# A graph layer on one core: one gather tile of four halves goes row by row through SP and ScalarE, and VectorE's turn is put in another order

## What was changed

- One tile of four halves is no longer gathered by GpSimd. The units 1 to 24 are taken in pairs; in the second half of the first unit of a pair GpSimd gathers 12 tiles and not 13 (from the second pair on, 11 times), and it leaves out the very last tile too. The 128 node numbers of such a tile are loaded into one partition; SP (80) and ScalarE (48, four in each of twelve turns) read them into registers and issue one DMA per row of 384 bytes into `row_sb`. A pair later SP copies `row_sb` into the place in `g_sb`.
- VectorE's turn has another order, and the selections of a turn stand in groups of (3, 3), (3, 4), (3, 4) and (3, 2), where they stood in (3, 3), (3, 3), (3, 3) and (4, 3).
- The loops of SP, ScalarE, VectorE and GpSimd run over pairs of units; TensorE's program is the same.

```diff
@@ -42,7 +42,15 @@
 KP = P
 assert AGGW >= N + WIN and KS <= P and 0 < REST <= HALF and TILES - UNITS * UNIT * BLOCK <= HTILES - PMAX
 PICKS = PMAX * TILE
-PICKS_LATE = 3
+PICK_PARTS = [(3, 3), (3, 4), (3, 4), (3, 2)]
+
+PAIR = 2
+ROW_SLOTS = [(0, 16), (16, 28), (28, 36), (36, 48), (48, 56), (56, 72), (72, 80)]
+ROW_TURNS = {4 + i: (80 + 4 * i, 84 + 4 * i) for i in range(PAIR * UNIT - 4)}
+ROW_J = HTILES - PMAX - 1
+ROW_LAST = TILES - 1 - UNITS * UNIT * BLOCK
+ROW_TILES = [(2 * u + 1) * HTILES + ROW_J for u in range(3, UNITS, PAIR)] + [TILES - 1]
+assert UNITS % PAIR == 1 and max(b for _, b in ROW_TURNS.values()) == TILE and HTILES - PMAX - ROW_J == 1
 
 
 def peg_before(u, k):
...
@@ -225,9 +236,40 @@
             each = max(0, min(BLOCK, HTILES - PEG[k] - q * BLOCK))
             first = BLOCK if k == 0 else each
             if known(u) and u == UNITS:
-                each_last = max(0, min(BLOCK, TILES - (UNITS * UNIT + s) * BLOCK))
+                each_last = max(0, min(BLOCK, TILES - 1 - (UNITS * UNIT + s) * BLOCK))
                 return 16 * (first + each * (UNITS - 1) + each_last)
             return 16 * first + 16 * each * u
+
+        def unit_of(at):
+            return PAIR * at[0] + 1 + at[1]
+
+        def last_slot(eng, at):
+
+            v, a = at
+            if a == 0 and not known(v):
+                eng.wait_ge(row_copied, 16 * v)
+            else:
+                eng.wait_ge(gathered[UNIT - 1], 16 * v + 16 * (2 + a))
+
+        def rows_free(eng, v):
+
+            eng.wait_ge(row_idx_in, 16 * v + 16)
+            eng.nop(nofuse=True)
+            if known(v):
+                eng.wait_ge(h_out, 32 * len(CHUNKS))
+            else:
+                eng.wait_ge(row_copied, 16 * v)
+            eng.nop(nofuse=True)
+
+        def row_numbers(engine, part):
+            return nc.values_load_multi_w_load_instructions(
+                row_idx[0:1, part[0]:part[1]], engines=[engine], min_val=0, max_val=N - 1,
+                skip_runtime_bounds_check_because="node numbers of the edge list are below N")[1]
+
+        def row_gathers(eng, part, rows):
+
+            for p, r in zip(range(*part), rows):
+                eng.dma_start(row_sb[p:p + 1, :], h_dram[bass.ds(r, 1), :]).then_inc(rows_in, 16)
 
         def flag_on(eng):
             eng.wait_ge(flag_ready, 1)
@@ -271,10 +313,28 @@
                     last_tiles = src_rows[bass.ds(h * HTILES + HTILES - PMAX, PMAX), :]
                     sp.dma_start(srcb[k][:, :], last_tiles.rearrange("t e -> (t e)").unsqueeze(0)
                                  .broadcast_to([NP, PICKS])).then_inc(srcb_in[k], 16)
+                if parts[0] is not None:
+                    row_gathers(sp, parts[0], row_numbers(mybir.EngineType.SP, parts[0]))
                 for q in range(HALF):
-                    wait_count(sp, gathered[HALF * k + q], landed(u - 1, HALF * k + q))
+                    if at is not None and HALF * k + q == UNIT - 1:
+                        last_slot(sp, at)
+                    else:
+                        wait_count(sp, gathered[HALF * k + q], landed(u - 1, HALF * k + q))
                     sp.nop(nofuse=True)
                 sp.dma_start(idx_sb[k][:, :], src[h]).then_inc(idx_in[k], 16)
+                if first is not None:
+                    rows_free(sp, first)
+                if parts[1] is not None:
+                    row_gathers(sp, parts[1], row_numbers(mybir.EngineType.SP, parts[1]))
+
+            def deliver(v, k, j):
+
+                u = PAIR * v + 1
+                sp.wait_ge(rows_in, 16 * TILE * v)
+                sp.nop(nofuse=True)
+                sp.wait_ge(msg_done, HALF * (2 * u + k - 1))
+                sp.nop(nofuse=True)
+                sp.dma_start(g_sb[k][:, j, :], row_sb[:, :]).then_inc(row_copied, 16)
 
             def transpose(u, k):
 
@@ -302,15 +362,27 @@
             for k in range(2):
                 transpose(k, 1 - k)
                 load_half(1, k)
-            with sp.Fori(1, UNITS - 1) as u:
+
+            def pair(v):
+                u = unit_of((v, 0))
                 transpose(u, 1)
-                load_half(u + 1, 0)
+                if not known(v):
+                    deliver(v, 1, ROW_J)
+                sp.dma_start(row_idx[:, :], row_src[:, bass.ds(TILE * v, TILE)]).then_inc(row_idx_in, 16)
+                load_half(u + 1, 0, (v, 0), (None, ROW_SLOTS[0]), first=v)
                 transpose(u + 1, 0)
-                load_half(u + 1, 1)
-            transpose(UNITS - 1, 1)
-            load_half(UNITS, 0)
-            load_attr(UNITS, 1)
-            transpose(UNITS, 0)
+                load_half(u + 1, 1, (v, 0), ROW_SLOTS[1:3])
+                transpose(u + 1, 1)
+                load_half(u + 2, 0, (v, 1), ROW_SLOTS[3:5])
+                transpose(u + 2, 0)
+                load_half(u + 2, 1, (v, 1), ROW_SLOTS[5:7])
+
+            pair(0)
+            with sp.Fori(1, UNITS // PAIR) as v:
+                pair(v)
+            deliver(UNITS // PAIR, 0, ROW_LAST)
+            sp.wait_ge(srcb_in[1], 16 * (UNITS + 1))
+            sp.wait_ge(idx_in[1], 16 * (UNITS + 1))
             flag = flag_on(sp)
             sp.wait_ge(fin_done, NC)
             sp.dma_start(out[(NC - 1) * NP:NC * NP, :], fin_sb[:, :]).then_inc(row_io, 16)
@@ -365,10 +437,15 @@
             pool.wait_ge(h_out, 32 * len(CHUNKS))
             gather(0, 0, HTILES)
             gather(0, 1, HTILES - PEG[1])
-            with pool.Fori(1, UNITS) as u:
+            with pool.Fori(1, 1 + PAIR) as u:
                 gather(u, 0, HTILES - PEG[0])
                 gather(u, 1, HTILES - PEG[1])
-            gather(UNITS, 0, TILES - UNITS * UNIT * BLOCK)
+            with pool.Fori(1 + PAIR, UNITS, PAIR) as u:
+                gather(u, 0, HTILES - PEG[0])
+                gather(u, 1, HTILES - PEG[1] - 1)
+                gather(u + 1, 0, HTILES - PEG[0])
+                gather(u + 1, 1, HTILES - PEG[1])
+            gather(UNITS, 0, TILES - UNITS * UNIT * BLOCK - 1)
             with pool.If(flag_on(pool) > 0):
                 pool.wait_ge(msg_done, BLOCKS)
 
@@ -439,11 +516,13 @@
                 a.copy(hT_v[:, 4 * i:4 * i + n, :],
                        ps_g[i % 2][0:D, 0:n * NP].rearrange("p (c n) -> p c n", c=n)).then_inc(node_sb, 1)
 
-            def turn(u, s, last=False):
+            def turn(u, s, last=False, part=None):
 
 
                 k, q = s // HALF, s % HALF
                 early = known(u) and u == 0 and s < HALF
+                if part is not None:
+                    rows = row_numbers(mybir.EngineType.Activation, part)
                 if early:
                     node_evacuate(2 * s)
                 relu(u, s)
@@ -457,6 +536,8 @@
                     own_copy(u - 1)
                 if s == STORE_S and not (known(u) and u == 0):
                     store(u - 1)
+                if part is not None:
+                    row_gathers(act, part, rows)
 
             for k in range(2):
                 attr_hi(0, k)
@@ -472,9 +553,17 @@
                 turn(0, s)
             act.wait_ge(node_sb, NODE_TASKS)
             act.wait_ge(own_rows, 1)
-            with act.Fori(1, UNITS) as u:
-                for s in range(UNIT):
-                    turn(u, s)
+
+            def pair(v):
+                u = unit_of((v, 0))
+                for i in range(PAIR * UNIT):
+                    if i == min(ROW_TURNS):
+                        rows_free(act, v)
+                    turn(u + i // UNIT, i % UNIT, part=ROW_TURNS.get(i))
+
+            pair(0)
+            with act.Fori(1, UNITS // PAIR) as v:
+                pair(v)
             for s in range(REST):
                 turn(UNITS, s, last=True)
             own_copy(NC - 1)
@@ -741,17 +830,21 @@
                 if q == 0 and part == 0:
                     wait_count(dve, peg_done, peg_before(u - 1, k) + PEG[k])
                 cols = slice((PMAX - PEG[k]) * TILE, PICKS)
-                c0, c1 = NC * q // HALF, NC * (q + 1) // HALF
-                mid = c1 - PICKS_LATE
-                for c in range(mid, c1) if part else range(c0, mid):
+                c0 = sum(map(sum, PICK_PARTS[:q])) + (PICK_PARTS[q][0] if part else 0)
+                for c in range(c0, c0 + PICK_PARTS[q][part]):
                     last = v.tensor_scalar(pick[k][:, c, cols], srcx[k][:, cols], float(c), None, ALU.is_equal)
                 if q == HALF - 1 and part:
                     last.then_inc(pick_done, 1)
 
-            def message(u, s):
+            def message(u, s, pos=None):
                 b, k, q = UNIT * u + s, s // HALF, s % HALF
                 dve.wait_ge(l2_done, b + 1)
-                dve.wait_ge(gathered[s], landed(u, s))
+                if pos is not None and s == UNIT - 1:
+                    last_slot(dve, pos)
+                else:
+                    dve.wait_ge(gathered[s], landed(u, s))
+                if known(u) and u == UNITS and s == ROW_LAST // BLOCK:
```

(68 more changed lines are left out.)

## What the kernel has to compute

```python
def _layernorm(x, axis=-1, eps=1e-05):
    m = jnp.mean(x, axis=axis, keepdims=True)
    v = jnp.var(x, axis=axis, keepdims=True)
    return (x - m) / jnp.sqrt(v + eps)

# x (3125, 96), src and dst (103125,) sorted by dst, edge_attr_17 (103125, 17)
h = jnp.maximum(_layernorm(x, axis=-1), 0.0)
def layer(x, edge_index, edge_attr, W1, b1, W2, b2, Ws, bs, Wn, bn):
    src, dst = (edge_index[0], edge_index[1])
    h = jax.nn.relu(edge_attr @ W1.T + b1)          # (E, 96)
    w = h @ W2.T + b2                               # (E, 96)
    msg = w * x[src]
    agg = jax.ops.segment_sum(msg, dst, num_segments=x.shape[0])
    return jax.nn.relu(x @ Ws.T + bs + agg @ Wn.T + bn)
return x + layer(h, ...)
```

## Baseline

| | value |
|---|---|
| median of three runs | 876.32 us (875.13 to 878.38) |
| time of the profiled execution | 867.51 us |
| its span | 865.6 us |
| busy: TensorE | 786.8 us (91%) |
| busy: TensorE's weight loads | 713.2 us (82%) |
| busy: GpSimd | 643.8 us (74%) |
| busy: VectorE | 568.9 us (66%) |
| busy: ScalarE | 228.8 us (26%) |
| DMA bytes | 81.96 MB, mean 95 GB/s |

### Its profile

One profiled execution on the slowest core, in us unless ns is written; L12 is line 12 of the kernel. 1 busy time (PEld: TensorE's weight loads), 2 busy tenths in 40 slices (PEclk: granted clock), 3 DMA queues, 4 the chain that ended last, 5 costly groups with the idle time before them and its releaser, 6 DMA issues.

```text
span 865.6 us, 23247 instructions
## 1 busy us (share of the span) xinstructions
PE 786.8 (91%) x7240; PEld 713.2 (82%) x7240; DVE 568.9 (66%) x2283; ACT 228.8 (26%) x355; POOL 643.8 (74%) x675
## 2 busy tenths in 40 slices
PE   0679999999999999999999999999999999999997
PEld 0568888888888888888888888888888888888886
DVE  7566666666666666666666666666666666666664
ACT  3622222222222222222222222222222222222221
POOL 4777777777777777777777777777777777777774
PEclk9999999999999999999999999999999999999998
DMA  7633543533443544443443453453353353354351
GB/s 200 116 77 79 110 91 81 114 86 81 103 97 81 103 97 83 96 103 81 95 107 81 89 110 81 84 116 81 81 118 83 81 113 85 81 112 89 81 109 31
DMA packets 156666, 81.96 MB, mean 95 GB/s; under 512 B 132326, under 2 KB 145232, under 8 KB 156654
## 3 DMA queue, kind: packets, MB, share of 16 engines
q1 hardware_dynamic: 132446, 48.24, 25.3%
q0 software_dynamic: 21088, 32.43, 18.8%
q10 hardware_dynamic: 3120, 1.15, 0.5%
HBM read 52.63 MB, written 2.40 MB: 64 GB/s over the span
## 4 chain that ended last, share of the span: by engine, by line
PE 64%; DVE 11%; POOL 10%; issue 10%; DVEq 3%; DMA 2%; ACT 1%; POOLq 0%; SPq 0%
PE ps_g L567 37%; PE ps_l L540 15%; POOL gathered L349 10%; PE ps_ag L552 7%; DVE pick L747 6%; PE ps_l L529 3%; DVEq L781 2%; DVE gathered L768 1%; DVE nat_r L720 1%; DMA stackT<-stack 1%; PE ps_l L521 1%; DMA x_sb<-x_in 0%; DVE msg L760 0%; DMA gathered<-h_rows,idx 0%; PE ps_l L519 0%
## 5 line engine op out<-in xcount | busy, mean ns | idle before, releaser
L349 POOL DMA_INDIRECT gathered<-h_rows,idx x659 | 635.0, 964 | 205.9 <-issue 200.2
L567 PE MATMUL ps_g<-h_part,pick 125*128 125x288 bf16 x3675 | 674.1, 286 | 39.3 <-DVE pick L747 39.3
L567 PEld LDWEIGHTS ps_g<-h_part,pick 125*128 125x128 bf16 x3675 | 354.6, 115 | 61.5 <-issue 46.9
L540 PE MATMUL ps_l<-w_sb,relu 97*128 97x96 f32 x1616 | 291.3, 264 | 0.0
L540 PEld LDWEIGHTS ps_l<-w_sb,relu 97*128 97x128 f32 x1616 | 267.1, 193 | 20.9
L747 DVE TENSOR_SCALAR pick<-srcx 125x384 bf16<-125x384 f16 x1250 | 264.6, 276 | 11.0 <-issue 10.4
L760 DVE TENSOR_TENSOR msg<-ps_l,gathered 128x384 f32<-128x384 f32 x202 | 112.3, 556 | 213.1 <-PE ps_l L540 206.5
L552 PEld LDWEIGHTS ps_ag<-hot,msg 128*96 128x96 f32 x1616 | 230.5, 165 | 25.2 <-DVE msg L760 2.8
L424 ACT ACTIVATE relu<-ps_l 96x512 f32<-96x512 f32 x202 | 119.7, 593 | 412.0 <-PE ps_l L529 410.7
L552 PE MATMUL ps_ag<-hot,msg 128*96 128x32 f32 x1616 | 225.2, 222 | 3.1 <-DVE aggT L788 2.9
L529 PE MATMUL ps_l<-stackT,w_s 122*96 122x512 bf16 x202 | 78.3, 388 | 5.9 <-DMA stackT<-stack 5.3
(11 more groups left out here) (71 smaller groups left out, 115.4 us busy)
## 6 DMA issues: line engine op xcount, KB each, us to landing
gathered<-h_rows,idx POOLq DMA_INDIRECT x659, 2.5
srcb<-src_rows SPq DMA_DIRECT2D x50, 187.5 KB
nat<-attr_half SPq DMA_DIRECT2D x52, 136.0 KB
out_rows<-fin_sb ACTq DMA_DIRECT2D x24, 46.9 KB
x_sb<-x_in SPq DMA_DIRECT2D x1, 1050.0 KB
idx<-src_half SPq DMA_DIRECT2D x51, 8.0 KB, 1.7
stackT<-stack SPq DMA_TRANSPOSE x51
x_sb<-x_in SPq DMA_DIRECT2D x2, 336.0 KB
```

The lines of the kernel that those rows point to most:

```text
L349: pool.indirect_dma_start(g_sb[k][:, j, :], None, h_dram[:, :], bass.IndirectOffsetOnAxis(ap=idx_sb[k][:, j:j + 1], axis=0)).then_inc(gath ...
L540: last = mm(ps_l2[s % 2][:, j * D:(j + 1) * D], r_sb[s % 2][:, j * TILE:(j + 1) * TILE], w2_sb[:, :], start=True, stop=True)
L567: last = mm(ps[:, 0:NPARTS * D], pick[k][:, c, at * TILE:(at + 1) * TILE], h_part[:, c].rearrange("p n f -> p (n f)"), start=(c == 0), sto ...
```

## Expected

The prediction took GpSimd's queue of gathers to bind, at 850.4 us of span against TensorE's 826. The 15 us gain less 1 us for register reads and small transfers gave 876.3 - 14 = 862 us, range 857 to 874.

## On the chip

The kernel now needs 1.6% more time.

The changed kernel takes 890.57 us (median of 4 runs, 886.96 to 892.57) against 875.73 us before on the same occasions: ratio 1.0165, 95% interval 1.0115 to 1.0216. It is slower by 1.65%, and lies outside the range of 857 to 874 us.

What follows compares the result with a forecast made beforehand.

Steps and rivals of the forecast that it cites:

- the queue of gathers sets the end: GpSimd's gathers, taken never to wait except for their own issue, bind at 850.4 us of span against TensorE's 826.
- the term of 12 gathers times 1.27 us: On GpSimd's queue, leaving out 12 gathers at 1.27 us each, issue included, takes away 15.2 us.
- the treatment of the new order as a gain only on TensorE's wait for the selections: VectorE moves about 1.3 us behind the selections' signal, more than TensorE's 0.82 us wait per half; 39.3 us in all.
- The other side: On ScalarE and SP, register reads and row issues make relu or index loads late: about 885 us; slower by over 0.5%: 0.09.
- 0.5 us in each of 200 turns: Loss from late relu or index loads that the prediction said would undo the 15 us and more.
- the 15 us: Gain from 12 fewer gathers on GpSimd's never idle queue, expected to shorten the span from 865.6 to 850.4 us.

## Afterwards

### Why the prediction was wrong

- **Main cause.** The change is slower because VectorE's new order makes GpSimd's indirect gathers longer, in a queue that hardly ever waits. The mean gather rose from 964 to 1020 ns; 647 gathers with their issue take 852.0 us where 659 took 835.2. With the new order alone (no row transfers, short loops) the kernel took 910.68 us, ratio 1.0431, and the gathers 1032 ns; with the row transfers alone it took 868.48 us, ratio 0.9948, at 969 ns.
- **What bounds the kernel was read rightly in the main.** The forecast was that the queue of gathers sets the end. That queue waits for others for 4.8 us of 890 in the steady part of the changed kernel. Of the 24.9 us between the profiled spans, 16.8 are its busy time and issue, about 5 its waits, and 3.3 the stretch behind its last gather's start. (The medians are only 14.8 us apart; the profiled execution before was a quick one.) TensorE is close behind: the chain of work followed back from the last instruction has 64% of the span on TensorE before and 52% after, and 10% and 11% on the gathers. With the order alone it has 13% on TensorE and 55% on the gathers.
- **The step that failed** is the term of 12 gathers times 1.27 us, taken as the whole change of that queue. It held the time of a gather fixed while VectorE's work was moved about beside it. The number of gathers did fall by 12, worth 15.2 us; the 56 ns on each of the other 647 cost 36.2 us, and the issue between them gave 4 to 5 us back.
- **The second step that failed** is the treatment of the new order as a gain only on TensorE's wait for the selections. That wait fell as forecast in direction, from 39.3 to 17.4 us and not to nothing, but the selections and attributes that were moved behind the addition to the sums cost the gathers more. That move alone, in the kernel before, took the time to 899.25 us (ratio 1.0249) and the gathers to 1007 ns; the new order without it took 878.39 us (ratio 1.0008) and 979 ns.
- **How a gather gets longer.** In all six kernels counted, a gather whose first 400 ns have none of VectorE's work from SBUF to SBUF takes 944 to 946 ns. With 300 ns or more of such work the mean is 972 ns before the change, 1095 after it and 1124 with the order alone. Messages and reductions, which read PSUM, cost nothing. Of 188 gathers that began under a single instruction of that work which was still running 120 ns later, 187 ended 812 to 830 ns after it did. The Trainium skill, SBUF — State Buffer, section "SBUF: two separate sides", says that VectorE and GpSimd share one pair of ports as an exclusive lock, and that GpSimd cannot write the descriptors of its transfers while VectorE runs an instruction in a two-port mode, such as an fp32 copy from SBUF to SBUF. By that rule a software-made gather pays and one issued from SP or ScalarE does not. The traces agree: the gathers stand until VectorE's instruction ends, while the row issues of SP and ScalarE take 228 and 235 ns (medians) with such work beside them and without. No run shows which of VectorE's instructions are in such a mode. The gathers stand under the selections, with one input in SBUF, and in the same way, for 1.24 us in all, under the attributes' instruction with two inputs in SBUF (`nat_r`).
- **The other side was named with the wrong mechanism.** It put 885 us on late relus and loads from the row issues; that this lies near the measured 890.57 us is luck. (Its 0.5 us in each of 200 turns would also be 100 us, and not 23.) The relu did come late: TensorE waited 26.0 us for it in 33 waits, where it waited 1.3 us with the row transfers alone. But with one transfer in place of the 128 rows of a tile, and the same order, that wait was gone and the kernel took 903.31 us, 13 us more than with them (ratio 1.0353 against 1.0165).
- **Even without the new order the 15 us were too much.** With the row transfers alone the gathers and their issue took 19.9 us less, but the queue, which was taken to wait for nothing, waited 9.6 us for free halves and indices. The last gather started 10.3 us earlier in the profiled execution, while the median fell by 4.4 us only: then TensorE and its 35.1 us of waits for the selections set the end.
- **A smaller cost that was not foreseen.** Loop bodies of two units are fetched again on each pass: 62 packets of instructions against 7, VectorE standing still for up to 2.6 us, and 915.99 us against 910.68 us between two kernels that differ in the length of the loops and in one last load.
- **Open.** The number of gathers of 960 ns or more rose from 72 to 184, and what all gathers took beyond 944 ns from 7.2 to 41.2 us, though no more of them begin under VectorE's work. The places of the two streams against each other decide: an instruction of VectorE that is over 110 to 120 ns into a gather costs it nothing, one that lasts longer holds it up, and at 87 gathers before the change a selection that began just before or after the gather ended late itself and the gather took 944 ns. Why a gather sometimes stands for two to four such instructions in a row, and what sets the places in each kernel, isn't settled. The row transfers together with the new order less the work behind the addition were not run.

### What to carry to other kernels

Where GpSimd issues indirect transfers without a pause, the length of one issue is part of the critical path and depends on what VectorE does at that moment. So after a reordering of VectorE, look first at the mean of the gathers and at its share that is over the usual length, and only then at the wait that the reordering was to cut. Test the parts of such a change one at a time, and together too: here the row transfers gained 0.5% by themselves, the new order cost 4.3% by itself, and both together cost 1.65%.

### What the runs showed of the hardware that was not expected

- An indirect gather of 128 rows took 940 to 947 ns undisturbed. One that began under a single VectorE instruction from SBUF to SBUF still running 120 ns later ended 812 to 830 ns after that instruction did (187 of 188 gathers), up to 1.24 us in all; if the instruction ended 110 to 120 ns into the gather, it cost nothing (25 gathers). Under the old order 259 gathers met 300 ns or more of VectorE's SBUF work and lost 28 ns each on average; with the new order alone 249 such gathers lost 180 ns each.
- In loops over one unit, queue 14 moved 7 packets of instructions in the whole execution; with bodies of two units it moved 62, and with the row transfers 68. The Trainium skill, Runtime: NRT & Kernel Launch, section "Instruction fetch mechanics", says that a taken branch to code that is not in the window stalls until it is fetched. The trace agrees in kind, with VectorE standing for up to 2.6 us.
- A DMA of one row of 384 bytes took 228 ns to issue on SP and 235 ns on ScalarE (medians), and the instruction that reads node numbers into registers 1040 ns on SP (about 11 numbers at a time) and 595 ns on ScalarE (4 at a time). 1,536 of these issues beside the rest left the kernel 0.5% faster than before.
